# Mamba stage: dBu from TensorE and diagonals of B, a scan per half, products with C on GpSimd

### What is the reference?

```python
def step(h, xs):                                  # one pixel of 16384, 256 channels, 16 states
    d_t, B_t, C_t, u_t = xs
    dA = jnp.exp(d_t[..., None] * A)              # A = -exp(A_log), [256, 16]
    h = dA * h + (d_t * u_t)[..., None] * B_t[:, None, :]
    y = jnp.einsum('bdn,bn->bd', h, C_t)
    return (h, y)
# around it, in layer 0:
xin, z = jnp.split(xn @ W_in.T, 2, axis=-1)       # xn: layer norm of the group norm of x
u = silu(causal depthwise conv of 4 taps (xin) + conv_b)
dt, Bm, Cm = jnp.split(u @ W_xproj.T, [8, 24], axis=-1)
delta = softplus(dt @ W_dt.T + b_dt)
y = (ys + u * D) * silu(z)
x = x + y @ W_out.T
# layer 1: x = x + deformable 3x3 convolution of the group norm of x
```

### Which lines change?

TensorE makes dBu for 15 of the 16 states. delta_u is turned into pixels by channels (`delta_u_turned`), and a matmul of it with the diagonal matrix of a block of 128 values of B gives dBu in PSUM: 4 blocks and 2 halves, 8 matmuls a state. The diagonals live in a cleared DRAM tensor; for each unit one DMA writes B's 16 x 512 values onto them, one element each, and four loads bring 15 states' blocks (512 columns each) into SBUF. State 8 keeps its dBu on GpSimd, and its dA goes to PSUM instead. The scan becomes one per half, each with one operand in PSUM; the ring of scan operands in PSUM holds two states. GpSimd makes the products with C. TensorE sums y over the states by matmuls of the identity with the products (512 columns), and no longer by turns; y is no longer turned back. The front part shares two PSUM banks (`work`) where it had four, u and the gate have two slots where they had three, and the projection of u moves from two units ahead to one.

```diff
+DIRECT = (8,)
+MADE = tuple(m for m in range(NS) if m not in DIRECT)
...
+PE_AT = {"z": 3, "u0": 4, "u1": 5, "skip": 6, "x_dbl": 7, "dt": 8, "out": 10, "turn_du0": 12, "turn_x1": 13,
+         "turn_du1": 13, "center": 14, "variance": 15}
+ACT_AT = {"root": 0, "silus": 5, "x_dbl": 8, "soft": 10, "take_x1": 12, "copy_du0": 13, "copy_x1": 15,
+          "copy_du1": 15, "square": 15}
+DVE_AT = {"norm": 0, "gate": 4, "deltas": 8, "count_x1": 12}
+POOL_AT = {"delta_u": 8}
+SUMMED_AT = {0: (12,), 1: (13,), 2: (14,), 3: (15,), 6: (0,), 7: (1, 2), 8: (3,), 9: (4, 5), 10: (6,), 11: (7,),
+             12: (8,), 13: (9,), 14: (10,), 15: (11,)}
...
+                sp.dma_start(diag_dram.ap()[:, :, b, :], zeros[:, :, :]).then_inc(M["diag_cleared"], 16)
...
+        ring = n.ps("scan_ring", [P, RS * NH, T])
...
+            def store_bc(U):
...
                 sp.wait_ge(x_dbl_ready, U + 1)
                 sp.dma_start(bc_dram[U % 2].rearrange("s n t -> (s n) t"), xdbl[R:XR, :]).then_inc(bc_stored, 16)
+                if U == 0:
+                    sp.wait_ge(M["diag_cleared"], 16 * TB)
+                else:
+                    for g in range(NG):
+                        sp.wait_ge(d_landed[g], 16 * U)
+                where = bass.AP(diag_dram, 0, ((TB * P, NS), (P, TB), (NS * TB * P + 1, P)))
+                with nc.allow_non_contiguous_dma(reason="diagonals"):
+                    sp.dma_start(where, xdbl[R:R + NS, :].rearrange("n (b t) -> n b t", b=TB)).then_inc(diag_stored, 16)
                 sp.wait_ge(bc_stored, 16 * (U + 1))
-                for g in range(NG):
...
+            def load_group(U, g):
+
+                js = group_of(MADE, g)
+                first, last = MADE[js[0]], MADE[js[-1]]
+                wait(sp, dbu_out, NH * ((U - 1) * NA + js[-1] + 1))
+                sp.dma_start(diag[:, js[0]:js[-1] + 1, :, :], diag_dram.ap()[:, first:last + 1, :, :])\
+                    .then_inc(d_landed[g], 16)
+                wait(sp, p_made, (U - 1) * NS + GN * (g + 1))
...
             def silus(U):
                 s = U % RU
...
                 wait(act, gated, U + 1 - RU)
                 for h in range(NH):
...
-                last.then_inc(z_ready, 1)
+                    act.wait_ge(z_out, NH * U + h + 1)
...
             def step(U, m):
                 i = U * NS + m
...
+                    if m in DIRECT:
+                        wait(act, scanned, NH * (i - RS) + h + 1)
+                        dst = ring[:, (NH * i + h) % (NH * RS), :]
+                    else:
+                        wait(act, scanned, NH * (i - RA) + h + 1)
+                        dst = dA[:, i % RA, h, :]
+                    last = nc.scalar.activation(dst, delta[:, U % 2, h, :], ACT.Exp, scale=M["a_neg"][:, h, m:m + 1])
...
+            def direct(U, j):
+
+                i = U * NS + DIRECT[j]
...
+                wait(pool, scanned, NH * (i - NS + 1))
+                nc.gpsimd.tensor_tensor(dbu[:, j, :, :], du[:, :, :], Bb[:, j:j + 1, :].to_broadcast([P, NH, T]),
+                                        ALU.mult).then_inc(dbu_made, 1)
...
+            def times_c(U, m):
...
+                pool.wait_ge(scanned, NH * (i + 1))
+                wait(pool, p_used, i + 1 - RP)
+                nc.gpsimd.tensor_tensor(pr[:, i % RP, :, :], hs[:, i % RH, :, :],
+                                        Cb[:, m:m + 1, :].to_broadcast([P, NH, T]), ALU.mult).then_inc(p_made, 1)
...
             def project_u(U, h):
...
+                wait(pe, hist_ready, U)
+                pe.wait_ge(z_ready, NH * U + h + 1)
...
+            def turn_du(U, part):
+
+                pe.wait_ge(du_ready, U + 1)
+                wait(pe, dut_ready, (2 * U + 1) * part)
+                for b in range(2):
+                    for h in range(NH):
+                        at = (b * NH + h) * P
+                        blk = 2 * part + b
+                        last = pe.transpose(work[:, 1, at:at + P], du[:, h, blk * P:(blk + 1) * P], K["ident"][:, :])
+                last.then_inc(du_turned, 1)
...
             def project_out(U):
...
+                wait(pe, delta_ready, min(U + 3, NU))
+                wait(pe, x1_copied, U)
...
+            def times_b(U, m):
+
+                i, j = U * NS + m, MADE.index(m)
+                if m == MADE[0]:
+                    pe.wait_ge(dut_ready, 2 * (U + 1))
+                if j == group_of(MADE, m // GN)[0]:
+                    pe.wait_ge(d_landed[m // GN], 16 * (U + 1))
+                for h in range(NH):
+                    wait(pe, scanned, NH * (i - RS) + h + 1)
+                    for b in range(TB):
+                        last = pe.matmul(ring[:, (NH * i + h) % (NH * RS), b * P:(b + 1) * P],
+                                         dut[:, U % 2, b, h * P:(h + 1) * P], diag[:, j, b, :], start=True, stop=True)
+                    last.then_inc(dbu_out, 1)
...
+            def add_state(U, m):
 
                 i = U * NS + m
                 pe.wait_ge(p_made, i + 1)
...
+                    last = pe.matmul(y[:, h, :], K["ident"][:, :], pr[:, i % RP, h, :], start=False, stop=m == NS - 1)
                 last.then_inc(p_used, 1)
...
+            def summed(U, m):
+                for s in SUMMED_AT.get(m, ()):
+                    if s > m:
+                        if U > 0:
+                            add_state(U - 1, s)
+                    elif U < NU:
+                        add_state(U, s)
...
             def scan(U, m):
...
+                wait(dve, p_made, i + 1 - RH)
+                for h in range(NH):
+                    slot = ring[:, (NH * i + h) % (NH * RS), :]
+                    if m in DIRECT:
+                        dve.wait_ge(dbu_made, direct_by(i))
+                        decay, drive = slot, dbu[:, DIRECT.index(m), h, :]
+                    else:
+                        dve.wait_ge(dbu_out, NH * (made_by(i) - 1) + h + 1)
+                        decay, drive = dA[:, i % RA, h, :], slot
+                    dve.tensor_tensor_scan(hs[:, i % RH, h, :], decay, drive, kept[:, m, h:h + 1],
+                                           ALU.mult, ALU.add).then_inc(scanned, 1)
...
```

More of the change, by code:

```diff
@@ L48 @@
 CAP = 18.0
[L54 to L57, removed]
+DIRECT = (8,)
+MADE = tuple(m for m in range(NS) if m not in DIRECT)
+NA, ND = len(MADE), len(DIRECT)
+PE_AT = {"z": 3, "u0": 4, "u1": 5, "skip": 6, "x_dbl": 7, "dt": 8, "out": 10, "turn_du0": 12, "turn_x1": 13,
[6 more added lines that the diff above has]
+             12: (8,), 13: (9,), 14: (10,), 15: (11,)}
 def wait(eng, sem, value):
@@ L286, in _, with made_by, direct_by, mamba_block @@
             link(dve.tensor_copy(M["shift"][:, :], shift_psum[:, 0:1]))
[L289 to L294, removed]
+def made_by(i):
+    U, m = divmod(i, NS)
+    return U * NA + sum(s <= m for s in MADE)
+def direct_by(i):
+    U, m = divmod(i, NS)
+    return U * ND + sum(s <= m for s in DIRECT)
+def mamba_block(nc, A, slabs, bc_dram, diag_dram, table, K, M):
+    RA, RS, RH, RP = 4, 2, 4, 5
+    RX, RU = 4, 2
     with ExitStack() as ctx:
@@ L303, in mamba_block @@
         delta = n.sb("delta", [P, 2, NH, T])
-        du = n.sb("delta_u", [P, 2, NH, 1 + T])
+        du = n.sb("delta_u", [P, NH, T])
+        dut = n.sb("delta_u_turned", [P, 2, TB, DI])
         xdbl = n.sb("x_dbl", [XR + 1, T])
-        soft = n.sb("soft", [P, NH, T])
-        Bb = n.sb("B_rows", [P, NS, NH + T])
+        diag = n.sb("B_diagonals", [P, NA, TB, P])
+        Bb = n.sb("B_rows", [P, ND, T])
         Cb = n.sb("C_rows", [P, NS, T])
-        dA = n.sb("dA", [P, RA, NH, 1 + T])
-        dbu = n.sb("dBu", [P, RD, NH, 1 + T])
-        hs = n.sb("states", [P, RH, NH, 1 + T])
+        dA = n.sb("dA", [P, RA, NH, T])
+        dbu = n.sb("dBu", [P, ND, NH, T])
+        hs = n.sb("states", [P, RH, NH, T])
+        kept = n.sb("states_kept", [P, NS, NH])
         pr = n.sb("states_C", [P, RP, NH, T])
-        kept = Bb[:, :, 0:NH]
         yg = n.sb("y_gated", [P, NH, T])
-        y_pix = n.sb("y_pixels", [P, TB, DI])
         x1_pix, table_stored = K["x1_pix"], K["table_stored"]
-        front = n.ps("front", [P, 4, T])
-        y_turn = n.ps("y_turned", [P, TB, DI])
+        work = n.ps("work", [P, 2, T])
         y = n.ps("y", [P, NH, T])
-        wo = y[:, 0, :]
-        x1_turn = y[:, 1, :].rearrange("p (r c) -> p r c", r=ROWS)
+        ring = n.ps("scan_ring", [P, RS * NH, T])
+        x1_turn = work[:, 0, :].rearrange("p (r c) -> p r c", r=ROWS)
         x_loaded = [n.sem(f"x_loaded{s}") for s in range(RX)]
         x1_stored = [n.sem(f"x1_stored{s}") for s in range(RX)]
-        bc_stored, layer1_loaded = n.sem("bc_stored"), n.sem("layer1_loaded")
-        b_landed = [n.sem(f"b_landed{g}") for g in range(NG)]
+        bc_stored, diag_stored, layer1_loaded = n.sem("bc_stored"), n.sem("diag_stored"), n.sem("layer1_loaded")
+        d_landed = [n.sem(f"diag_landed{g}") for g in range(NG)]
         c_landed = [n.sem(f"c_landed{g}") for g in range(NG)]
```

(168 more changed lines are left out.)

153 lines of the change are left out of this document (70 added, 83 removed).

### Where does the old version spend its time?

How to read it: one execution, slowest core, us unless ns; L and a number is a source line. 1 busy time by engine, 2 the same in 40 slices (tenths; PEclk the granted TensorE clock), 3 DMA queues, 4 the chain that set the end, 5 groups by cost and what they waited for, 6 DMA issues and landing times. The chain is left out here.

```text
span 3991.4 us, 27874 instructions; the slowest of 8 cores (3930.1 to 3991.4 us)
## 1 busy us (share of the span) xinstructions
PE 2535.3 (64%) x9701; PEld 1667.1 (42%) x9701; DVE 3412.6 (85%) x1837; ACT 1245.1 (31%) x2252; POOL 2511.9 (63%) x1140
## 2 busy tenths in 40 slices
PE   3566666666666656666666666666456758577776
PEld 1333333333433333334333333333345646456564
DVE  3999999999999999999999999999944537545555
ACT  2343344333433433334334333343310101011110
POOL 0666666656666566566566565656637868868886
PEclk8666666666666666666666666666557869678877
DMA  5333334434333344333334443333334555545554
GB/s 158 121 102 102 102 115 136 130 110 123 102 102 102 118 134 130 113 118 102 102 102 124 134 127 112 116 102 100 100 108 143 165 153 157 172 129 169 173 167 142
DMA packets 230674, 500.43 MB, mean 125 GB/s; under 512 B 21099, under 2 KB 98054, under 8 KB 213126
## 3 DMA queue, kind: packets, MB, share of 16 engines
q1 hardware_dynamic: 180372, 340.07, 28.3%
q0 software_dynamic: 47360, 157.32, 13.7%
q10 hardware_dynamic: 2802, 1.25, 0.1%
HBM read 444.55 MB, written 54.02 MB: 125 GB/s over the span
## 5 line engine op out<-in xcount | busy, mean ns | idle before, releaser
L561 POOL TENSOR_TENSOR dBu<-delta_u,B_rows 128x1026 f32<-128x1026 f32 x512 | 1641.6, 3211 | 963.8 <-DVE states L719 819.8
L719 DVE TENSOR_TENSOR_SCAN states<-dA,B_rows,dBu 128x1025 f32<-128x1025 f32 x512 | 1994.9, 3901 | 0.0
L638 PE MATMUL y_turned<-ident,states_C 128*128 128x128 f32 x4096 | 849.7, 378 | 1058.2 <-DVE states_C L728 894.7
L638 PEld LDWEIGHTS y_turned<-ident,states_C 128*128 128x128 f32 x4096 | 685.6, 195 | 1363.9 <-DVE states_C L728 1170.5
L912 POOL DMA_INDIRECT gathered<-table,index x576 | 772.4, 1341 | 232.9 <-issue 154.0
L728 DVE TENSOR_TENSOR states_C<-states,C_rows 128x1024 f32<-128x1024 f32 x512 | 795.4, 1558 | 0.0
L503 ACT ACTIVATE dA<-delta,a_neg 128x512 f32<-128x512 f32 x1024 | 675.6, 707 | 0.1
L495 ACT ACTIVATE B_rows<-states 128x2 f32<-128x2 f32 x510 | 104.5, 205 | 1706.0 <-DVE states L719 1705.6
L1071 DVE TENSOR_TENSOR gathered<-gathered,wts 128x2048 f32<-128x2048 f32 x144 | 330.0, 2294 | 315.8 <-DMA gathered<-table,index 309.1
L987 PE MATMUL sampled_psum<-ident,pair_sums 128*128 128x128 f32 x2304 | 403.8, 339 | 225.2 <-DVE pair_sums L1078 122.5
L987 PEld LDWEIGHTS sampled_psum<-ident,pair_sums 128*128 128x128 f32 x2304 | 364.1, 244 | 271.0 <-DVE pair_sums L1078 146.0
(11 more groups left out here) (121 smaller groups left out, 1420.9 us busy)
## 6 DMA issues: line engine op xcount, KB each, us to landing
B_rows<-bc_dram SPq DMA_DIRECT2D x128, 1024.0 KB, 12.6
C_rows<-bc_dram SPq DMA_DIRECT2D x128, 1024.0 KB, 10.6
table<-x_pixels SPq DMA_DIRECT2D x128, 256.0 KB, 6.7
gathered<-table,index POOLq DMA_INDIRECT x576
gn_x<-in_x SPq DMA_DIRECT2D x8, 1024.0 KB, 11.7
x_tile<-in_x SPq DMA_DIRECT2D x32, 256.0 KB, 6.6
x_slabs<-x_tile SPq DMA_DIRECT2D x32, 256.0 KB, 2.0
out<-x_slab SPq DMA_DIRECT2D x16, 256.0 KB
```

The source lines that it names most:

```text
L561: nc.gpsimd.tensor_tensor(dbu[:, i % RD, :, :], du[:, U % 2, :, :], Bb[:, m:m + 1, NH - 1:].to_broadcast([P, NH, 1 + T]), ALU.mult).then_i ...
L638: last = pe.matmul(y_turn[:, blk, h * P:(h + 1) * P], pr[:, i % RP, h, blk * P:(blk + 1) * P], K["ident"][:, :], start=m == 0 and blk % 2 ...
L719: dve.tensor_tensor_scan(both(hs, i % RH), both(dA, i % RA), both(dbu, i % RD), kept[:, m, 0:1], ALU.mult, ALU.add).then_inc(scanned, 1)
```

### How fast was the old version?

| | us |
|---|---|
| time, median of 3 runs (lowest to highest) | 3999.56 (3987.3 to 4020.72) |
| the profiled execution: span of its slowest core | 3991.4 |
| spans of the 8 cores | 3930.1 to 3991.4 |
| busy in the span: VectorE | 3412.6 (85%) |
| busy: TensorE matmuls | 2535.3 (64%) |
| busy: GpSimd | 2511.9 (63%) |
| busy: ScalarE | 1245.1 (31%) |
| one row of B's or C's DMA (1 MB, four states) to landing, median | 12.6 and 10.6 |

### What happened to the run time?

The edit saved 7.2% of the run time.

The changed kernel took 3810.18 us (median of 4 runs, 3705.14 to 4167.7) against 3993.43 us (3981.55 to 4020.72) for the kernel before. The ratio is 0.9283, with a 95% interval of 0.9218 to 0.9348: 7% faster. The profiled execution took 3710.62 us, and its slowest core 3708.8 us.

The account below looks back on a forecast made before the run. TensorE was to replace VectorE as the bound, at 94 us a unit against 88: 32 x 5.7 + 20 = 200 us on top of 4000. Predicted 4190 us, between 3890 and 4570.

Parts of the forecast that it names:

- The move of the products to GpSimd: Scan stage: products with C leave VectorE, which then needs 66 to 72 us a unit and stops being the bound.
- the size of TensorE's work: Scan stage: summing y, projections, skip and statistics 56 us, dBu 25 us, with the turns 82 us a unit at full clock.
- the two records of a 512-column f32 matmul: TensorE, scan stage: records start 0.53 us apart at the full clock; 106 of them a unit make 56 us.
- the prediction's best case: Scan stage: TensorE never idles and holds the full clock; a unit takes 84 to 85 us, about 3890 us in all.
- its own chain: Scan stage: 82 us at mean clock near 0.92 gives 89, plus 7 of bubble is 96, less overlap 94 us a unit.
- The mean clock of 0.92: TensorE, scan stage: assumed mean granted clock near 0.92, which with 82 us of work gives 89 us a unit.
- The pause of 7 us: TensorE, each unit: first projection of u waits for the gate's SiLU, that for the gated product; about 7 us.
- Sizes on the other engines: Scan stage, per unit: VectorE 66 to 72 us with its small operations, GpSimd 57 us; both below 88.
- The 8192 four-byte writes of the diagonals: Each unit: unpriced, assumed to fit into the 40 us TensorE's work leaves between x_dbl and the next unit.
- The start costs: Start of the kernel: some 20 us more than before.

### Why was the prediction wrong?

It forecast a slower kernel, 4190 us between 3890 and 4570, because TensorE would become the bound at 94 us a unit (512 pixels, 32 of them in the scan stage) where VectorE had set 88. TensorE did become the bound, but at 79.1 us, and the kernel took 3705 to 3711 us where the kernel before took 3993.

**The main cause of the gain.** Before, a unit took 88.4 us because VectorE was never idle: 16 scans of 3.90 us and 16 products of 1.56 us, both stretched by GpSimd's dBu beside them. With nearly all of that dBu left out of the old kernel, it took 3039 us and a unit 59.2, the scan 2.44 and the product 1.20 us. The change moves dBu to TensorE and into PSUM, and that takes the stretching away: a pair of half scans is 2.53 us although GpSimd still works beside it. With the scan's added operand read from SBUF, everything else as changed, the mean half scan was 2.19 us in place of 1.27, and the whole gain was lost (4012 us, ratio 1.013 to the kernel before). The move of the products to GpSimd, which the prediction named first as what frees VectorE, carried little: with them back on VectorE the kernel took 3788 us, 2% more, and when the gate (SiLU of z) also had three buffer slots again in place of two, the unit was 73.6 us, against 73.5 with the products on GpSimd. GpSimd was then only 6% busy; whether the operand in PSUM is needed at all with the products on VectorE was not tested. What sets the new time is TensorE's own work, 73.5 us a unit at the full clock, and 5.6 us for its only wait: with the gate's third slot alone given back the wait was gone, TensorE was busy all of the time at clock 1.00, and the kernel took 3534 and 3571 us. That its work is the bound rests on this and on the sum below; no run made the work smaller without adding a wait.

**The step that failed** is the size of TensorE's work, put at 82 us a unit at the full clock where 73.5 was measured, and in it one term: the two records of a 512-column f32 matmul (its two entries in the trace) were said to start 0.53 us apart "at the full clock (2.4 GHz)". The two weight loads that this rests on were read in a stretch that did not have the full clock. The window of the kernel before around them says 0.81 (the third number from the end), between its two levels of 1.2 and 2.4 GHz:

```profile
1520.00:1525.00 5.00, 4.81 (x10) 1.69 (x8) 5.00 (x3) 1.43 (x3) 5.00 (x2) 0.81 0.93 302
```

At granted clock 1.00 the spacing is 0.43 us, and 0.43 / 0.81 is the 0.53 that was read. On the 106 such records of a unit this is 45.6 us in place of 56. With dBu at 15 x 1.78 = 26.7 us (25 was said) and 12 records of turns at about 0.11 us, 1.3 us, the sum is 73.6 us in place of 82; 73.5 was measured. So even the prediction's best case, no pause and the full clock, came to 84 to 85 us, 11 us more than was measured in just that case, with the gate's third slot given back. With the sum put right, its own chain (a mean clock of 0.92, 7 us of pause, 2 us of overlap) gives 73.6 / 0.92 + 5 = 85 us a unit, less than 88.4: this term alone turned the forecast from faster to slower. The rest, from 85 to 79.1, is in two further terms that were too large.

**The mean clock of 0.92** was a guess above two readings, 0.64 in the old scan stage and 0.83 in a stretch of the second layer, in both of which TensorE pauses often. The changed scan stage had 0.97, with one pause of TensorE a unit. The Trainium skill ("TensorE: Matmul & The Clock Gate", "Part 1: The HAM clock gate") puts it so that "activity releases the throttle"; the trace agrees, with 0.64 at 64% busy, 0.97 at 95% and 1.00 at 100%.

**The pause of 7 us** was at its place and of the kind foreseen: the projection of u behind the gate's SiLU behind the gated product. It was 3.7 us long, with the last 1.6 us of one pair of scans in it; when the scans were slow (added operand in SBUF, 4.3 us a pair) it was 8.7 us long, with 6.7 us of scans in it. The price in the changed kernel is 5.6 us, since the eight records behind the pause took 5.1 us in place of 3.6; these 1.5 us and the 3.7 are 5.2 of the 5.6. With 73.6 us, 3.7 us of wait and 1.5 us of slow records the unit would have been put at 78.8 us, and 79.1 was measured.

**Sizes on the other engines.** VectorE was given 66 to 72 us a unit and was busy 41.6; GpSimd was given 57 and needed 42 (18 x 2.35). The prediction took both durations from a kernel in which the two engines hold each other up. It didn't ask whether they still would. This changed no bound in the sum, but the short durations are what the gain rests on: with the added operand in SBUF, and so a mean of 2.19 us for the half scan and 2.91 for the product, the pause grew to 8.7 us and the unit to 86.6.

**What held.** The bound moves from VectorE to TensorE. The 8192 four-byte writes of the diagonals, for which the prediction had no price and only assumed that they fit, do fit: issued at 1517.17 us, the first load behind them follows at 1538.44, 21 us later, and TensorE waits for no load from 200 us on. The start costs 25.9 us (20 was said).

```profile
1517.17 0.58 SPq L402 DMA_DIRECT2D diag_dram<-x_dbl  x1
1538.44 0.33 SPq L418 DMA_DIRECT2D B_diagonals<-diag_dram  x1
```

### What carries over to other kernels?

Before a record's spacing is called that of the full clock, read the granted clock of the very stretch that it stands in, and scale. When two engines work side by side on SBUF, compare an instruction's shortest duration with its median (2.32 against 4.27 us for the old scan): the gap points to the price of the neighbour, and here it came true, as the median was 2.34 us once the neighbour's work was left out. Where an operand lies can matter more than which engine has the instruction: with the products on GpSimd, the scan's operand in PSUM and not in SBUF was worth 8%, and the products' move itself 2%. When an engine without slack has one wait a unit, look for the buffer that makes it wait: one more slot of the gate was worth 176 us between the profiled executions.

### What did the runs show of the hardware that was not expected?

- A scan of 512 f32 columns with one of its large operands in PSUM took 1.25 to 1.28 us, with GpSimd 52% busy beside it and with GpSimd 6% busy. With both in SBUF and GpSimd's f32 products beside it, it took 1.25 to 3.33 us, and GpSimd's product 2.34 to 3.32 us. The Trainium skill ("SBUF — State Buffer", "SBUF: two separate sides") says that a VectorE instruction with two SBUF inputs and a GpSimd one that reads SBUF exclude each other for a whole instruction, "the other fully blocks". The trace agrees in the main: the longest scan, 3.33 us, is 1.25 us plus most of a product of 2.35. But a pair of scans and a product, 2.45 and 2.35 us when undisturbed, came round every 4.3 to 4.4 us and not 4.8, so the measured times overlap a little.
- With TensorE busy without a pause the clock stayed at 1.00 (2.4 GHz) for 2200 us on end, and 4820 records went through in each 1000 us. A pause of 3.7 us was followed by a stretch of 5 us at 0.70.
- The 0.81 of the kernel before is no mixture of the two levels. Each window of 1 us from 1520 to 1525 us has 0.81, and the weight loads in it start evenly, 0.52 to 0.53 us apart. Behind the pause of the changed kernel the spacing was 0.85 us at a granted clock of 0.50, then 0.43 at 1.00.
